# A graph network on one core: VectorE's half of the byte-to-bf16 casts written as a maximum over an axis of length one

## The chip, the cores and the metric

The kernel runs on one core of a Trainium2 chip. The metric is the device time of one execution in microseconds. In the text PE is TensorE, PEld its weight load, DVE is VectorE, ACT is ScalarE, POOL is GpSimd and SP is SyncE.

## The reference, cut to what matters

A graph has 12,500 nodes with 64 features and 212,500 edges sorted by target. Four layers follow each other, each one `x = x + layer(relu(layernorm(x)))`:

```python
edge_index = jnp.stack([src, dst])
h = relu(layernorm(x)); x = x + segment_sum(h[src] * W, dst)
h = relu(layernorm(x)); x = x + two SAGE convolutions, each segment_sum(x[src], dst) / count @ W_l.T + b + x @ W_r.T
h = relu(layernorm(x)); x = x + attention with a segment softmax over the edges' features
h = relu(layernorm(x)); x = x + segment_sum(h[dst] @ W.T + b, src) / count
```

The listing is shortened. What matters is that the sums over neighbours (one in the first layer, two in the second, one in the fourth) are all products of the same sparse matrix of edge counts, or of its transpose, with a table of 64 features per node. The layer with the softmax gathers rows instead.

## The kernel before, in words

**The products.** The kernel writes the edge counts as a dense matrix of bytes in DRAM (`cells`): T = 98 tiles of 128 output nodes, each with 107 blocks of 128 x 128 bytes. It multiplies this matrix four times, as p = 0, 1, 2 and 4 (p = 4 uses the transposed one). One tile is read in NC = 9 chunks of CK = 12 blocks, so 128 x 1536 bytes a chunk. SP loads a chunk into a ring of bytes (`raw`, line 928), one of two engines turns its bytes into bf16 in a second ring (`conv`, lines 266 to 276), and PE multiplies its 12 blocks (the last chunk of a tile has 11) with the table, which holds three bf16 terms for each fp32 value (line 1329). ACT's casts are line 1102, DVE's are line 276 itself, since `tensor_copy` is handed in as `copy`.

**Who casts what.** `owner` gives ACT every third chunk in product 0 and DVE the two others. In the other products they alternate. DVE thus has 588 of the 882 chunks of product 0 and 441 in each of the others.

**Order on DVE.** Each engine's program is one fixed order. In `conv_at(t, c)` DVE casts the chunk that lies LA0 = 3 (product 0) or LA1 = 8 chunks ahead of the chunk that PE works on by the program's count. Ring slots number 5 and 10, so a cast waits until PE has used the chunk 5 or 10 before it. After `conv_at` come, at given c, the sums of the tile before (`sums_out`, lines 558 and 559) and other work.

**Product 0** shares its time with a forward and a backward scan over the edges for the softmax. For t < 28 each tile carries five forward steps: PE makes edge features (line 1290), DVE scans them (line 571), ACT writes the result out by DMA. From t = 28 each tile carries two backward steps: scan (580) at c = 1 and 3, subtraction (586) at c = 2 and 4, ACT's exponential (1122) and load of maxima (1112), multiplication (592) at c = 4 and 6, and PE's transposes (1312, 1313) at c = 5 and 7. PE may start the features of a step only when DVE has scanned the step before, and they share two PSUM buffers.

**Products 1, 2 and 4** have, once in B7 = 7 tiles, a tail on DVE: after `sums_out` at c = 1 it makes the rows that PE transposes at c = 3 or 4 (lines 639 to 643 in product 1, 671 to 545 in product 2, 778 and 779 in product 4).

**The scatters.** POOL builds the two matrices with 3,328 indirect DMAs (line 823), one after the other: the first 1,664 before and during the start of product 0, then half of the rest at the start of product 1 and half at the start of product 2.

Of the kernel before, what the change touches and what calls it, by code (L numbers as in the profile page):

```python
# [78 lines left out]
def gnn_kernel(nc, x, first_row, first_dst, dst_blk, dst_cols, src_cols, src_keys, dst_keys, ea2, w0, w1, b1, w2, b2, wfcr, wfc,  # L79
# [3 lines left out]
    ALU = mybir.AluOpType  # L83
    ACT = mybir.ActivationFunctionType
    AX = mybir.AxisListType
    ds = bass.ds
    ctx = ExitStack()
    with ctx:
# [171 lines left out]
        def serial(p, t, c=0):  # L260
            return (ORD[p] * T + t) * NC + c
# [7 lines left out]
        def conv(eng, copy, me, p, q):  # L269
            ready, made, raw, ring, nu, nr = ring_of(p)  # L270
            if owner(p, q) != me:
                return
            eng.wait_ge(ready[q % nu], 16 * (q // nu + 1))
            if q >= nr:
                eng.wait_ge(used(p), q - nr + 1)
            copy(ring[:, q % nr, :], raw[:, q % nu, :]).then_inc(made[me], 1)  # L276

        def ends(p):
            return {0: (0, T * NC), 1: (0, 2 * T * NC), 2: (0, 2 * T * NC), 4: (2 * T * NC, 3 * T * NC)}[p]

        def ahead(p):
            return LA0 if p == 0 else LA1

        def conv_first(eng, copy, me, p):
            for q in range(ends(p)[0], ends(p)[0] + ahead(p)):
                conv(eng, copy, me, p, q)

        def conv_at(eng, copy, me, p, t, c):
            q = serial(p, t, c) + ahead(p)
            if q < ends(p)[1]:  # L290
                conv(eng, copy, me, p, q)
# [26 lines left out]
        def _(dve):  # L318
            V = nc.vector
            steps = [0]  # L320

            def link(ins):
                steps[0] += 1
                ins.then_inc(s_prep, 1)
                dve.wait_ge(s_prep, steps[0])
                return steps[0]
# [195 lines left out]
            third(3)  # L522
            link(V.memset(tab[1][:, 0:T, F3:TW], 1.0))

            def three(terms):
                return terms.rearrange("p (a c) -> p c a", a=3)

# [26 lines left out]
            def sums_out(p, t, counts=None):  # L554
                m, b = t // B7 % 2, t % B7
                dve.wait_ge(used(p), serial(p, t + 1))
                if counts is not None:
                    link(V.tensor_copy(counts, bank[t % 2][:, F3:WC]))
                V.tensor_reduce(aggs[:, m, b, 0:F], three(bank[t % 2][:, 0:F3]), AX.X, ALU.add).then_inc(read(p), 1)
                if b == B7 - 1:  # L560
                    dve.wait_ge(read(p), ORD[p] * T + t + 1)

            def fwd(st):
                h = st % 2
                dve.wait_ge(f_lg[st % 4], 32 * (st // 4 + 1))
                if st >= 2:
                    dve.wait_ge(f_st[h], 16 * (st // 2))
                dve.wait_ge(f_mm, st + 1)
                if st:
                    dve.wait_ge(f_scan, st)  # L570
                V.tensor_tensor_scan(f_pm[h], f_gate[st % 4], eh[h], f_pm[1 - h][:, SB - 1:SB], ALU.add, ALU.max).then_inc(f_scan, 1)  # L571

            def bwd_scan(st):
                h = st % 2
                dve.wait_ge(b_lg[h], 32 * (st // 2 + 1))
                if st:
                    dve.wait_ge(b_carry, st)
                    dve.wait_ge(b_sub, st)
                dve.wait_ge(b_max, st + 1)
                V.tensor_tensor_scan(mx[:, ::-1], b_gate[h][:, ::-1], eh[h][:, ::-1], carry[:, :], ALU.add, ALU.max).then_inc(b_scan, 1)  # L580
                dve.wait_ge(b_scan, st + 1)
                V.tensor_copy(carry[:, :], mx[:, 0:1]).then_inc(b_carry, 1)

            def bwd_sub(st):
                dve.wait_ge(b_mm, st + 1)
                V.tensor_tensor(b_pm[st % 3], eh[st % 2], mx, ALU.subtract).then_inc(b_sub, 1)  # L586

            def bwd_mul(st):
                dve.wait_ge(b_ex, st + 1)
                if st:  # L590
                    dve.wait_ge(b_full, st * NB)
                V.tensor_tensor(xe, eh[st % 2], b_pm[st % 3], ALU.mult).then_inc(b_xe, 1)

            def tail0(m):
                link(V.tensor_tensor(rows7(xs, m), rows7(xs, m), aggs[:, m % 2, :, 0:F], ALU.add))
                norm(rows7(xs, m), hrow[:, :, :])
                marks["tab", 1, m] = split(hrow[:, :, :], tab[1], m)

            dve.wait_ge(s_gate, 64)
            link(V.memset(f_pm[1], 0.0))  # L600
            conv_first(dve, V.tensor_copy, 1, 0)
            for t in range(T):
                st = (t - FWD_T) * 2
                for c in range(NC):
                    conv_at(dve, V.tensor_copy, 1, 0, t, c)
                    if c == 0 and t:
                        sums_out(0, t - 1, has[:, t - 1:t])
                        if t % B7 == 0:
                            tail0(t // B7 - 1)
                    if t < FWD_T:  # L610
                        if c % 2 == 0:
                            fwd(t * FWD_N + c // 2)
                    elif c == 1:
                        if st == 0:
                            dve.wait_ge(s_carry, 32)
                        bwd_scan(st)
                    elif c == 2:
                        bwd_sub(st)
                    elif c == 3:
                        bwd_scan(st + 1)  # L620
                    elif c == 4:
                        bwd_mul(st)
                        bwd_sub(st + 1)
                    elif c == 6:
                        bwd_mul(st + 1)
# [24 lines left out]

            def layer(p, tail, rest):
                if p != 2:
                    conv_first(dve, V.tensor_copy, 1, p)
                for t in range(T):
                    m = t // B7 - 1
                    for c in range(NC):
                        conv_at(dve, V.tensor_copy, 1, p, t, c)
                        if c == 1 and t:
                            sums_out(p, t - 1, aggs[:, m % 2 if t % B7 == 0 else t // B7 % 2, (t - 1) % B7, F:F1] if p == 4 else None)
                            if t % B7 == 0:  # L660
                                tail(m)
                        if c == 2 and m >= 0 and t % B7 == 1:
                            rest(m)
                sums_out(p, T - 1, aggs[:, (NBAT - 1) % 2, B7 - 1, F:F1] if p == 4 else None)
                tail(NBAT - 1)
                rest(NBAT - 1)

            layer(1, tail1, rest1)

            def tail2(m):  # L670
# [5 lines left out]
            def rest2(m):  # L676
# [3 lines left out]
                marks["rest", 1, m] = link(V.tensor_tensor(rows7(hk, m), cen[:, :, :], sq[:, :, :], ALU.add))  # L680

            layer(2, tail2, rest2)

            dve.wait_ge(s_dcol, 16)
# [50 lines left out]
            with dve.Fori(0, TURNS) as i:  # L735
                ga = hots(i, 0, load_last(dve, i * UT))
                for a in range(UT):
                    t, hb, a7 = i * UT + a, a // B7, a % B7
# [42 lines left out]
            def rest4(m):  # L781
                dve.wait_ge(t_free[2], 3 * (m + 1))
                link(V.tensor_tensor(cen[:, :, :], lin[:, :, 0:F], each(rs7[:, :]), ALU.mult))
                marks["rest", 2, m] = link(V.tensor_tensor(rows7(xs, m), rows7(xs, m), cen[:, :, :], ALU.add))

            layer(4, tail4, rest4)

        @block.gpsimd
# [726 lines left out]
```

## Time and profile before

| | |
|---|---|
| time, median of 3 runs | 13127.72 us (13115.98 to 13128.88) |
| the profiled execution, its own time | 13136.14 us |
| its span, first to last instruction | 13134.3 us |
| DVE busy | 4313.0 us, 33% |
| PE busy | 6145.6 us, 47% |
| POOL busy | 5175.3 us, 39% |
| casts on DVE (line 276) | 1911, busy 1825.8 us |
| casts on ACT (line 1102) | 1617, busy 2393.5 us |

Busy shares are means over stages that have different limits: the preparation (sorting, clearing), three stretches of scatters, product 0 with the scans, the dense parts of products 1, 2 and 4, and the layer of gathers. So a stage has to be read by itself. The granted TensorE clock is given as a share of full speed: 1.00 is 2.4 GHz and 0.50 is 1.2 GHz.

### The profile page before, as it was taken

The numbers are of one execution on the slowest core, as the hardware profiler recorded it, in microseconds if no ns is written. First come the engines' busy times: TensorE is split into PE (matmuls) and PEld (weight loads), VectorE is DVE, ScalarE is ACT, GpSimd is POOL, SyncE is SP. The second block draws the span as 40 slices with busy tenths as digits, with TensorE's granted clock in tenths as the row PEclk, the third lists the DMA queues.
The fourth block names the chain that finished last, engine by engine and source line by source line (L and its number), as shares of the span: only waits on it lengthen the run. The fifth ranks groups of instructions, "written<-read, shape, count | busy, mean of one in ns | idle before, by whom it ended". The sixth has DMA issues, their size and how long they took to land.

```text
span 13134.3 us, 135430 instructions
## 1 busy us (share of the span) xinstructions
PE 6145.6 (47%) x50938; PEld 5324.7 (41%) x50939; DVE 4313.0 (33%) x5302; ACT 3043.6 (23%) x2647; POOL 5175.3 (39%) x5056
## 2 busy tenths in 40 slices
PE   0011111117777776111599311299644443444999
PEld 0000000005556565000499300199633333333999
DVE  8800000006655555000255100055322222222555
ACT  0100000001344444000377200177400000000676
POOL 0167777770000000777300577600255555565000
PEclk8555555558999998555799655599866666666999
DMA  9940000008987666000366200166422222222565
GB/s 366 360 126 25 22 17 26 25 22 326 346 285 253 215 216 210 7 6 6 93 192 192 59 6 6 27 187 188 126 61 61 62 64 58 62 64 61 179 193 178
DMA packets 1352370, 1634.62 MB, mean 124 GB/s; under 512 B 288082, under 2 KB 1216339, under 8 KB 1351327
## 3 DMA queue, kind: packets, MB, share of 16 engines
q1 hardware_dynamic: 1041941, 1349.82, 32.2%
q10 hardware_dynamic: 148944, 219.91, 4.6%
q0 software_dynamic: 160896, 57.06, 2.5%
q8 instruction: 367, 6.01, 0.2%
q14 instruction: 222, 1.82, 0.0%
HBM read 1087.40 MB, written 538.71 MB: 124 GB/s over the span
## 4 chain that ended last, share of the span: by engine, by line
issue 44%; POOL 20%; PE 16%; another core or an unknown queue 13%; DVE 5%; ACT 1%; SPq 1%; DVEq 0%; DMA 0%; POOLq 0%; ACTq 0%
POOL cells L823 20%; PE pair L1329 14%; DVE u L355 2%; DVE u L356 1%; PE pair L1415 1%; SPq L997 0%; DVE u L716 0%; ACT u L1037 0%; POOL tab L830 0%; PE flip L1396 0%; PE flip L1446 0%; DVEq L699 0%; PE wide L1272 0%; PE flip L1389 0%
## 5 line engine op out<-in xcount | busy, mean ns | idle before, releaser
L1329 PE MATMUL pair<-tab,u 128*128 128x193 bf16 (+1 forms) x41944 | 4047.4, 251 | 3787.1 <-issue 3722.7
L1329 PEld LDWEIGHTS pair<-tab,u 128*128 128x128 bf16 x41944 | 3645.3, 99 | 4205.6 <-issue 4088.0
L823 POOL DMA_INDIRECT cells<-val,idx x3328 | 3547.9, 1066 | 1635.9 <-issue 1052.7
L1102 ACT ACTIVATE u<-u 128x1536 bf16<-128x1536 uint8 x1617 | 2393.5, 1482 | 5825.5 <-remote 2458.2
L276 DVE CAST u<-u 128x1536 bf16<-128x1536 uint8 x1911 | 1825.8, 959 | 4096.7 <-remote 2399.3
L880 POOL DMA_INDIRECT u<-zrows,stage x1664 | 1579.4, 949 | 2091.3 <-DMA zrows<-batch 945.9
L1415 PE MATMUL pair<-u 128*128 x4880 | 1133.8, 398 | 1625.7 <-DVE u L716 1395.5
L1415 PEld LDWEIGHTS pair<-u 128*128 128x128 f32 x4880 | 1032.0, 239 | 1721.9 <-issue 1718.7
L830 POOL DMA_INDIRECT tab<-trow,sel x36 | 38.8, 1079 | 3302.4 <-DMA trow<-tab 3292.6
L1290 PE MATMUL wide<-u,wbd 128*128 128x512 f32 (+1 forms) x1120 | 588.6, 644 | 905.2 <-DVE u L580 402.4
L571 DVE TENSOR_TENSOR_SCAN u<-u,wide 128x768 f32<-128x768 bf16 x140 | 253.8, 1813 | 1508.3 <-remote 1191.3
L1290 PEld LDWEIGHTS wide<-u,wbd 128*128 128x128 f32 x1120 | 243.6, 237 | 1161.6 <-issue 1105.1
L716 DVE TENSOR_TENSOR u<-wide,idx 128x512 f32<-128x512 f32 x610 | 404.8, 687 | 838.1 <-remote 541.6
L1099 ACT ACTIVATE sd<-var,epsc 128x7 f32<-128x7 f32 x14 | 4.2, 300 | 2768.8 <-DVE var L763 2768.8
L699 DVE TENSOR_TENSOR u<-u (+1 forms) x208 | 143.6, 691 | 1085.4 <-SPq L1011 905.4
L1312 PE MATMUL flip<-ident,u 128*128 128x128 f32 x840 | 252.7, 319 | 102.7 <-ACT u L1130 102.7
L580 DVE TENSOR_TENSOR_SCAN u<-u,carry,wide 128x768 f32<-128x768 bf16 x140 | 253.5, 1811 | 123.4 <-ACT wide L1112 119.8
L1122 ACT ACTIVATE u<-u 128x768 f32<-128x768 f32 x140 | 118.1, 844 | 671.9 <-DVE u L586 671.9
L1130 ACT ACTIVATE u<-flip 128x512 f32<-128x512 f32 x420 | 234.1, 591 | 127.0 <-PE flip L1313 127.0
L1312 PEld LDWEIGHTS flip<-ident,u 128*128 128x128 f32 x840 | 192.4, 229 | 129.3 <-ACT u L1130 129.3
L1313 PE MATMUL flip<-ident,u 128*128 128x128 f32 x840 | 235.6, 299 | 0.0
L355 DVE TENSOR_TENSOR u<-u 128x1024 f32<-128x1024 f32 x171 | 209.5, 1225 | 74.3 <-ACT u L1037 68.9
(191 smaller groups left out, 2272.8 us busy)
## 6 DMA issues: line engine op xcount, KB each, us to landing
u<-cells SPq DMA_DIRECT2D x3528, 192.0 KB
cells<-zt SPq DMA_DIRECT2D x196, 1728.0 KB, 16.2
u<-in_ea SPq DMA_DIRECT2D x280, 384.0 KB, 3.7
ex_d<-u ACTq DMA_DIRECT2D x280, 384.0 KB, 4.6
u<-ex_d SPq DMA_DIRECT2D x208, 512.0 KB
pm_d<-u ACTq DMA_DIRECT2D x140, 384.0 KB
u<-pm_d SPq DMA_DIRECT2D x140, 384.0 KB, 4.6
cells<-val,idx POOLq DMA_INDIRECT x3328
```

The lines of the kernel that those rows point to most:

```text
L276: copy(ring[:, q % nr, :], raw[:, q % nu, :]).then_inc(made[me], 1)
L355: kstep(V.tensor_tensor(y0, x0, x1, ALU.min))
L571: V.tensor_tensor_scan(f_pm[h], f_gate[st % 4], eh[h], f_pm[1 - h][:, SB - 1:SB], ALU.add, ALU.max).then_inc(f_scan, 1)
L580: V.tensor_tensor_scan(mx[:, ::-1], b_gate[h][:, ::-1], eh[h][:, ::-1], carry[:, :], ALU.add, ALU.max).then_inc(b_scan, 1)
L716: V.tensor_tensor(ohf[not first][:, k:k + CH // 2, :], base, dcol[:, ds(g * CH + k, CH // 2)].unsqueeze(2).to_broadcast([P, CH // 2, P]), ...
L823: return pool.indirect_dma_start(out=cells[i], out_offset=bass.IndirectOffsetOnAxis(ap=col.bitcast(u32), axis=0), in_=of, in_offset=None)
L880: pool.indirect_dma_start(out=ring3[:, slot, k, :], out_offset=None, in_=zrows, in_offset=bass.IndirectOffsetOnAxis(ap=stage[:, st, c:c + ...
L1102: return S.activation(to, of, ACT.Copy)
L1290: mm = M(eh[h][:, a:b], wbd[:, :], edges[:, a:b], start=True, stop=True)
L1312: TP(flip[w % 2][:, n * 2 * P:n * 2 * P + P], b_pm[st % 3][:, cols], ident[:, :])
L1329: mm = M(bank[t % 2][:, 0:width], ring[:, q % nr, (j - c * CK) * P:(j - c * CK + 1) * P], table[:, j, 0:width], start=j == 0, stop=j == TJ ...
L1415: mm = M(bank[a % 2][:, 0:F3], ohf[not first][:, k, :], exr[:, ds(g % XR, 1), k, :].rearrange("p o c -> p (o c)"), start=first and k == 0, ...
```

## The change

DVE's casts are no longer `tensor_copy` but a `tensor_reduce` with the operation maximum, over a last axis of length one that is added to the input. The result is the same bf16 values. ACT's casts, the owners, the rings and the order stay.

```diff
+            def cast(to, of):
+                return V.tensor_reduce(to, of.unsqueeze(2), AX.X, ALU.max)
+
...
-            conv_first(dve, V.tensor_copy, 1, 0)
+            conv_first(dve, cast, 1, 0)
...
-                    conv_at(dve, V.tensor_copy, 1, 0, t, c)
+                    conv_at(dve, cast, 1, 0, t, c)
...
-                    conv_first(dve, V.tensor_copy, 1, p)
+                    conv_first(dve, cast, 1, p)
...
-                        conv_at(dve, V.tensor_copy, 1, p, t, c)
+                        conv_at(dve, cast, 1, p, t, c)
```

## Rows read from the trace of the kernel before

**Rows 1.** Stages: length, busy PE, PEld, DVE, ACT, POOL, clock, DMA share, GB/s.

```profile
3000.00:3560.00 560.00, 433.19 (x3109) 330.30 (x3109) 380.06 (x373) 131.19 (x111) 0.00 (x0) 0.91 1.00 362
3560.00:5230.00 1670.00, 1186.66 (x9297) 996.22 (x9295) 973.19 (x1183) 746.59 (x900) 0.00 (x0) 0.91 0.72 239
...
6385.00:7330.00 945.00, 901.37 (x10376) 883.20 (x10377) 507.98 (x629) 668.45 (x507) 10.57 (x12) 0.98 0.61 183
...
12200.00:13134.00 934.00, 921.63 (x10695) 920.29 (x10693) 479.92 (x686) 662.52 (x476) 4.40 (x4) 0.99 0.61 187
```

**Rows 2.** DVE's casts in the three scatter stretches: length, DVE busy, clock, DMA, GB/s.

```profile
700.00:3000.00 2300.00, 42.06 (x44) 0.50 0.12 32
5255.00:6385.00 1130.00, 16.86 (x18) 0.50 0.04 6
7345.00:8440.00 1095.00, 17.40 (x17) 0.50 0.04 6
```

**Rows 3.** Groups of instructions: count, busy us, mean ns, idle before them.

```profile
L276 DVE CAST u<-u 128x1536 bf16<-128x1536 uint8 x1911 | 1825.8, 959 | 4096.7 <-remote 2399.3 <-PE pair L1329 1212.4 <-issue 375.5
...
L559 DVE TENSOR_REDUCE batch<-pair 128x64 f32<-128x192 f32 x392 | 138.9, 354 | 145.3 <-remote 75.3 <-PE pair L1329 33.8 <-issue 29.3
...
L640 DVE TENSOR_REDUCE u<-tab 128x448 f32<-128x1344 bf16 x14 | 21.8, 1555 | 0.5
```

**Rows 4.** Timeline of one backward tile, chosen rows: start, length, engine, instruction, idle before.

```profile
4399.88 0.16 DVE L558 COPY has<-pair 128x1 f32<-128x1 f32 x1 [4.03 <-PE pair L1329]
...
4400.35 0.95 DVE L276 CAST u<-u 128x1536 bf16<-128x1536 uint8 x1
...
4401.22 1.81 DVE L580 TENSOR_TENSOR_SCAN u<-u,carry,wide 128x768 f32<-128x768 bf16 x1
...
4403.14 0.96 DVE L276 CAST u<-u 128x1536 bf16<-128x1536 uint8 x1
...
4403.17 1.53 PE L1290 MATMUL wide<-u,wbd 128*128 128x512 f32 x4 [2.30 <-DVE u L580]
...
4404.73 0.96 DVE L586 TENSOR_TENSOR u<-wide,u 128x768 f32<-128x768 f32 x1 [0.64 <-PE wide L1290]
...
4409.36 2.90 PE L1290 MATMUL wide<-u,wbd 128*128 128x512 f32 x4 [2.62 <-DVE u L580]
...
4412.30 0.96 DVE L586 TENSOR_TENSOR u<-wide,u 128x768 f32<-128x768 f32 x1 [1.14 <-PE wide L1290]
...
4416.68 0.96 DVE L592 TENSOR_TENSOR u<-wide,u 128x768 f32<-128x768 f32 x1 [2.19 <-PE flip L1313]
...
4423.71 0.16 DVE L558 COPY has<-pair 128x1 f32<-128x1 f32 x1 [4.03 <-PE pair L1329]
```

**Rows 5.** Timeline of PE in another backward tile, first features.

```profile
4555.85 2.90 PE L1290 MATMUL wide<-u,wbd 128*128 128x512 f32 x4 [2.30 <-DVE u L580]
```

**Rows 6.** Timelines of scatters: after an ACT cast, around a DVE cast, around a reduce.

```profile
5606.09 1.21 POOL L823 DMA_INDIRECT cells<-val,idx  x1 [0.89 <-issue]
...
5637.51 0.96 DVE L276 CAST u<-u 128x1536 bf16<-128x1536 uint8 x1 [66.24 <-remote]
5637.70 1.60 POOL L823 DMA_INDIRECT cells<-val,idx  x1 [0.30 <-issue]
...
5639.69 1.91 POOL L823 DMA_INDIRECT cells<-val,idx  x1 [0.39 <-issue]
...
7909.31 1.09 POOL L823 DMA_INDIRECT cells<-val,idx  x1 [0.30 <-issue]
...
7909.75 0.36 DVE L559 TENSOR_REDUCE batch<-pair 128x64 f32<-128x192 f32 x1 [29.34 <-issue]
```

**Rows 7.** Timelines of products 1 and 2: a steady cast, then PE at both tails.

```profile
6761.83 0.96 DVE L276 CAST u<-u 128x1536 bf16<-128x1536 uint8 x1 [1.05 <-PE pair L1329]
...
6767.28 0.98 PE L1366 MATMUL flip<-ident,u 128*128 128x128 f32 x7 [0.63 <-DVE u L640]
...
8860.66 0.95 PE L1389 MATMUL flip<-ident,batch 128*64 128x128 f32 x7 [2.54 <-DVE batch L545]
```

## The prediction

> **What bounds the kernel now.** I read the page's 40 slices first, to cut the span into stages; then the table of stages, to see which resource is full in each; then the timeline inside each stage, to see what a cast stands in front of. The table shows four kinds of stage in which casts run. In the forward part of product 0 the DMA engines are full, share 1.00 at 362 GB/s. In its backward part nothing is full: DVE is busy 973 of 1670 us, PE 1187, DMA 0.72. That is the mark of a chain that passes from engine to engine. In products 1 and 4 PE is the bound, with 901 of 945 and 922 of 934 us, and DVE is busy about half of the time [rows 1]. In the three scatter stretches, together 4525 us, the clock is 0.50 and only 44 + 18 + 17 = 79 DVE casts run [rows 2]. POOL issues its scatters there one after another with 0.30 us between them [rows 6], so POOL sets when these stretches end. The layer of gathers has no casts.
>
> **What one cast will cost.** The trace has no reduce of 1536 elements, but two others that fix a line. 192 elements take 354 ns and 1344 take 1555 ns, so 1152 elements more cost 1201 ns, 1.043 ns each, and the fixed part is 154 ns [rows 3]. The second gives out 448 results and the first 64, so results cost nothing that shows. For 1536 elements this gives 0.154 + 1.602 = 1.756 us, against 0.959 for the cast [rows 3]: +0.80 us, 1911 times, 1.52 ms more DVE work. The lower bound is no change in length, if the chip runs a reduce over one element like a copy; for the upper bound see the last rival. The next DVE instruction starts 0.87 us after the start of a 0.95 us cast [rows 4], so a reduce holds the engine for about 1.67 us. The Trainium skill (page "VectorE: DVE Perf Modes", section "The TRN2 errata") gives 58 cycles plus one cycle an element at 0.96 GHz for SBUF to SBUF. That would be an estimate of 1.66 us and a backward term, below, of some 50 us instead of 62. The rows' fixed part is larger, and the measurement decides.
>
> **Backward part, 70 tiles (t = 28 to 97).** One tile takes 4423.71 - 4399.88 = 23.83 us. The chain, in order: PE ends the tile, DVE sums, the cast of c = 1 at 4400.35, at once the scan at 4401.22, PE's features at 4403.17, the subtraction at 4404.73, ACT's exponential and maxima, the second scan, PE's second features at 4409.36, and from there chunks, transposes and chunks on PE until the tile ends [rows 4]. The six casts of a tile stand differently on it:
> - c = 1: between the sums and the scan, nothing covers it. +0.80.
> - c = 2: starts at 4403.14; with 1.67 us the subtraction can start at 4404.81 instead of 4404.73. +0.08, as 0.64 us of idle time covers the rest.
> - c = 4: in front of the multiplication; the subtraction behind it has 1.14 us of idle time, and 0.80 fits.
> - c = 5: the next instruction waits 2.19 us for PE. Hidden.
> - c = 7 and 8: 1.60 together, and the next sums wait 4.03 us. Hidden. These casts are for chunks that PE reaches a tile later.
>
> Behind the late scan stand, on DVE, everything of the tile, and on PE the features; both are on the chain, so nothing gives it back. The term is 70 x 0.88 = 62 us. Seven-tile tails come on top of ten of these tiles and don't change it.
>
> **Forward part.** 146 casts would cost at most 146 x 0.80 = 117 us if all lay bare, and nothing if the full DMA engines cover them. DVE is busy 380 of 560 us and has room for 117 more [rows 1]. At a share of 1.00 the stage must take what the bytes take, so I choose near nothing, 6 us, and keep both ends.
>
> **Products 1, 2, 4, dense part.** DVE's steady casts start each 0.96 + 1.05 = 2.01 us, two chunks of PE [rows 7]. 1.67 us fits, with 0.34 to spare each time. So about 1270 casts that grow by 1.0 ms in sum cost nothing by themselves; their cover is the 1.05 us in which DVE waits for PE. The work that DVE does apart from casts in product 1 (508 us less 441 - 18 = 423 casts of 0.96 leaves 102 of 945 us [rows 1, 2]) raises DVE with 423 x 1.67 to about 810 of 945: close, not full. Bare are the tails. At tile t, t a multiple of 7, one cast stands between PE's last chunk and the sums, and PE waits for the tail: 0.63 us in product 1, 2.54 in product 2 [rows 7]. Where t is even the cast is released by the last chunk itself and all of +0.80 shows. Where it is odd it starts one chunk (0.92 us, 11 blocks) sooner, and shows 1.67 - 0.92 = 0.75. Product 2: 13 tails x 0.78 = 10 us. Product 1: in seven of thirteen PE waits now and pays 0.80, in the others some 0.35 us of cover is left and they pay 0.4: 8 us. Product 4's tail is two instructions on 7 columns and PE shows no wait for it: 0, at most 13 x 0.8 = 10 us.
>
> **Scatter stretches, the gain.** PE is not hindered by a longer cast here: the DVE cast waited 66.24 us for its data. But POOL is. A scatter takes up to 1.09 us; the one that overlaps a DVE cast takes 1.60, and the gap behind it is 0.39 instead of 0.30. The next takes 1.91. That one starts after the cast has ended, at the time of the chunk load that the cast released, and a load after an ACT cast costs POOL about 0.7 us as well (gap 0.89, then 1.21) [rows 6]. So 0.5 to 0.7 us belong to DVE's cast itself, and up to 0.82 + 0.60 = 1.4 to both. Does a reduce do the same? Where a scatter meets L559's reduce of 0.36 us it stays at 1.09 [rows 6]; that reads PSUM, so it is near but not the same. The Trainium skill (page "SBUF — State Buffer", section "Who interferes with whom") says that copies and casts in their two-port modes lock ports that DVE shares with GpSimd, and that a reduce never does. By it the relief is certain; by the rows alone it is likely. I take 0.55 x 79 = 43 us off. Bounds: 1.4 x 79 = 111 off, or, if the reduce blocks POOL for its whole length, 0.80 x 79 = 63 on.
>
> **Sum.** 62 + 6 + 8 + 10 - 43 = +43 us on the profiled execution's own 13136, which is 13179. The median of the runs is 8 us lower, so 13171; I say 13172.
>
> **Rivals.**
> - *No relief for POOL*: the stall of 1.60 comes from something that a reduce does too. Then +86 (13214) without relief, up to +149 (13277) if it blocks longer. For it: no reduce from SBUF meets a scatter. Chance 0.16.
> - *A second slow stretch of PE*: the four features matmuls take 1.53 us at clock 1.00 and 2.90 at half of it; at present usually the second set of a tile is slow, after 2.62 us of idle PE, and the first, after 2.30, rarely [rows 4, 5]. The change makes the first gap 3.1 and the second 2.7. If both are slow in the 60 tiles without a tail, 60 x 1.37 = 82 more: +125 (13253). Against it: where the first set is slow now, the second usually is not. Chance 0.10.
> - *The slow stretch moves into waiting*: a longer period shifts where the low clock falls. If it costs about 0.9 us less a tile it pays for the longer cast, and the sum is -19 (13109), within 0.2%. Chance 0.10.
> - *Faster*: the same mechanism to its end, the low clock leaves the features altogether. 60 x 1.37 = 82 off, sum -39 (13089). It decides from 69 us off, 50 of 60 tiles. Chance 0.08. Another 0.05 for a relief of 1.4 us a cast together with part of this.
> - *The change does nothing*: a reduce over one element runs at the cast's 0.96 us. 0 (13128). Chance 0.04.
> - *The reduce is far slower*: two cycles an element would make 3.36 us, 31.5 x 3.27 = 103 us of casts for seven tiles that now take about 945 x 31.5 / 423 = 70, and with the rest of its work DVE bounds three products: some 40 us for each of 40 dense groups of seven tiles, 1.6 ms more. The 448 results at no cost speak against it. Chance 0.03.
>
> **How the numbers follow.** My forecast has 0.44. A measurement of this kernel tells 0.2%, 26 us, from no change. The likeliest case spreads from 13145 to 13215, by the forward part's few tens of us and the relief of 0.4 to 0.8 a cast; 0.06 of it lies within 26 us. Slower: 0.38 + 0.16 + 0.10 + 0.03 = 0.67. Same: 0.06 + 0.10 + 0.04 = 0.20. Faster: 0.13. The range leaves out the far slower reduce, the fastest and the largest blocking: 13100 to 13275; the likeliest case's own is 13145 to 13215.
>
> **What would show it.** Line 276 as TENSOR_REDUCE at 1.75 us; backward tiles at 24.7 us, with the scan 0.8 us later behind the sums; PE's wait at L1366 and L1389 up by 0.8; scatters of 1.60 us at DVE's casts gone, and the three stretches shorter by some 24, 10 and 9 us; DMA share still 1.00 in the forward part; products 1, 2 and 4 otherwise unchanged. Wrong would make it: a cast of another length, features at half clock more or less often, or DVE late in the forward part.

## The result, and the profile after

The changed kernel takes 13208.51 us (median of 8 runs, 13196.09 to 13220.48) against 13122.68 us (median of 8, 13100.14 to 13136.35) for the kernel before. The ratio is 1.0066, with a 95% interval of 1.0055 to 1.0077. So it is 86 us slower, 0.66%. The profiled execution took 13206.06 us and has a span of 13204.3 us.

The groups of instructions of the changed kernel (columns as in [rows 3]). The group L276 is now L526:

```profile
L526 DVE TENSOR_REDUCE u<-u 128x1536 bf16<-128x1536 uint8 x1911 | 3308.7, 1748 | 3075.9 <-remote 2567.2
L826 POOL DMA_INDIRECT cells<-val,idx x3328 | 3549.0, 1066 | 1636.8 <-issue 1053.4
```

The reduce takes 1.748 us, and the line drawn through two other reduces had given 1.756. DVE works 1.48 ms more, and 1.4 ms of that costs nothing. The question is where the 86 us came from.

The table of stages of the changed kernel (length, then busy us of PE, PEld, DVE, ACT and POOL, granted clock, DMA share, GB/s). It shows the forward part of product 0, its backward part, then products 1, 2 and 4 without their scatter stretches. [rows 1] has the stages of before, cut a little wider:

```profile
3005.90:3500.10 494.20, 370.79 (x2665) 275.39 (x2663) 421.46 (x306) 94.10 (x66) 0.00 (x0) 0.94 1.00 359
3500.10:5267.00 1766.90, 1233.45 (x9718) 1048.93 (x9718) 1326.44 (x1228) 773.15 (x939) 0.00 (x0) 0.91 0.71 238
6432.00:7360.00 928.00, 891.41 (x10281) 873.82 (x10281) 817.25 (x617) 660.49 (x497) 1.10 (x2) 0.98 0.62 184
8528.00:9485.00 957.00, 894.12 (x10208) 878.82 (x10207) 823.19 (x652) 643.66 (x479) 0.96 (x1) 0.96 0.59 173
12282.00:13195.00 913.00, 913.00 (x10651) 912.85 (x10649) 806.24 (x678) 659.95 (x471) 0.00 (x0) 1.00 0.64 189
```

With every stage cut at the same events in both traces (the sums of a tile on DVE, the first and last scatter), the two profiled executions compare like this:

| stage, us | before | after | difference | term of the prediction |
|---|---|---|---|---|
| start to the end of tile 27, product 0 | 3471.7 | 3500.1 | +28 | +6 |
| backward part, tiles 28 to 97 | 1746.3 | 1767.2 | +21 | +62 |
| three scatter stretches | 2380.7, 1138.0, 1138.6 | 2380.4, 1138.5, 1139.1 | +1 | -43 |
| product 1, from last scatter to last sums | 915.0 | 928.1 | +13 | +8 |
| product 2, the same | 933.0 | 956.8 | +24 | +10 |
| product 4 | 914.7 | 913.4 | -1 | 0 |
| gathers (no casts) | 2809.3 | 2797.3 | -12 | none |

The gathers vary from 2779 to 2812 us over the runs of this study in which they were not touched, so -12 is spread between executions. The first scatter stretch lies inside the first row; the other rows follow each other. Without the gathers they add up to +86 us, which is also the difference of the medians. With the gathers, and some 4 us less in the hand-overs between stages, the two profiled executions differ by 70 us.

The tile of the backward part in the changed kernel, its DVE rows and PE's first features:

```profile
4419.31 1.74 DVE L526 TENSOR_REDUCE u<-u 128x1536 bf16<-128x1536 uint8 x1
4420.97 1.80 DVE L583 TENSOR_TENSOR_SCAN u<-u,carry,wide 128x768 f32<-128x768 bf16 x1
...
4422.92 1.53 PE L1293 MATMUL wide<-u,wbd 128*128 128x512 f32 x4 [3.09 <-DVE u L583]
...
4424.56 0.95 DVE L589 TENSOR_TENSOR u<-wide,u 128x768 f32<-128x768 f32 x1
```

Against [rows 4] the scan starts 1.66 us after the cast instead of 0.87, and PE's idle time ahead of its features is 3.09 instead of 2.30. The first step of the chain went as forecast. Yet an ordinary tile takes 24.10 us on average instead of 23.85, not 24.7.

The features matmuls (line 1290, now 1293), over the backward part, first of before and then of after:

```profile
L1290 PE MATMUL wide<-u,wbd 128*128 128x512 f32 (+1 forms) x560 | 300.7, 675 | 402.4 <-DVE u L580 402.4
```

```profile
L1293 PE MATMUL wide<-u,wbd 128*128 128x512 f32 (+1 forms) x560 | 270.7, 616 | 434.3 <-DVE u L583 434.3
```

PE idles 32 us longer, and is busy 30 us less with the same 560 matmuls. There are two sets of four features matmuls in a tile. Leaving out the ten tiles behind a tail, 56 sets took over 2.2 us before (a set at full clock takes 1.53, one at half clock 2.90 [rows 4]), and 31 after: first sets 11 and then 25, second sets 45 and then 6.

PE at a tail of product 1, then at two tails of product 2 that follow each other:

```profile
6552.15 0.98 PE L1369 MATMUL flip<-ident,u 128*128 128x128 f32 x7 [1.42 <-DVE u L643]
...
8932.31 0.95 PE L1392 MATMUL flip<-ident,batch 128*64 128x128 f32 x7 [3.34 <-DVE batch L548]
8933.10 3.77 PE L1332 MATMUL pair<-tab,u 128*128 128x192 bf16 x24
...
9002.07 1.70 PE L1392 MATMUL flip<-ident,batch 128*64 128x128 f32 x7 [2.72 <-DVE batch L548]
9003.57 2.90 PE L1332 MATMUL pair<-tab,u 128*128 128x192 bf16 x24
```

The waits of [rows 7] were 0.63 and 2.54: +0.79 and +0.80. But in product 2 the 24 matmuls behind the wait now take 3.77 us, where in the kernel before they take 2.17 behind 2.54 us of idle time. Over the whole of product 2, PE's waits alternate between 2.54 and 2.72 us before and between 3.34 and 2.72 after: at every other tail DVE waited for ACT's square root anyway (1.46 us before, 0.66 after), and the late sums only shorten that wait. Matmuls at half clock follow behind PE's wait at 2 of the first 13 tails before and at all 13 after. Where the wait is 3.34 the 24 matmuls take about 3.8 for 2.17 us; where it is 2.72, the transposes take 1.70 for 0.95 and the 24 matmuls some 2.9. At these the wait itself is as long as before, and why the clock now falls there no run shows.

Scatters around a reduce, POOL and DVE:

```profile
5636.84 1.09 POOL L826 DMA_INDIRECT cells<-val,idx  x1 [0.30 <-issue]
5638.24 1.09 POOL L826 DMA_INDIRECT cells<-val,idx  x1 [0.30 <-issue]
5639.64 1.79 POOL L826 DMA_INDIRECT cells<-val,idx  x1 [0.30 <-issue]
5641.74 1.80 POOL L826 DMA_INDIRECT cells<-val,idx  x1 [0.30 <-issue]
...
5638.04 1.75 DVE L526 TENSOR_REDUCE u<-u 128x1536 bf16<-128x1536 uint8 x1 [62.65 <-remote]
```

The scatter at 5638.24 lies wholly inside the reduce and takes 1.09, not 1.60 as beside the cast in [rows 6]. Two long ones follow at the reduce's end, when the chunk's load is released. So the scatter of 1.60 is gone, but hardly any time is: in [rows 6] the two slow scatters start at 5637.70 and 5639.69, and the next one follows in this row of the kernel before:

```profile
5641.90 0.96 POOL L823 DMA_INDIRECT cells<-val,idx  x1 [0.31 <-issue]
```

The two took 4.20 us together, where two steady ones take 2.80. Beside the reduce the two long ones take 4.20 us as well (5639.64 to 5641.74 + 1.80 + 0.30). Added up over the casts of the three stretches, the scatters around a DVE cast lose some 62 us against a pace of 1.40 before and some 57 beside the reduces. The three stretches are as long as before to within 1 us.

### The profile page after: what moved, and what is told of

It reads as the page before. It is cut to its first block, busy times and chain, and to the rows that moved or that the text cites. A ratio compares the mean times of both kernels' runs of the same rounds, so it can differ in the third digit from the quotient of the medians.

```text
span 13204.3 us, 135430 instructions
## 1 busy us (share of the span) xinstructions
PE 6156.1 (47%) x50938; PEld 5343.3 (40%) x50939; DVE 5764.6 (44%) x5302; ACT 3041.7 (23%) x2647; POOL 5177.5 (39%) x5056
## 4 chain that ended last, share of the span: by engine, by line
issue 44%; POOL 20%; PE 16%; another core or an unknown queue 13%; DVE 5%; ACT 1%; SPq 1%; DVEq 0%; DMA 0%; POOLq 0%; ACTq 0%
POOL cells L826 20%; PE pair L1332 14%; DVE u L355 2%; DVE u L356 1%; PE pair L1418 1%; SPq L1000 0%; ACT u L1040 0%; DVE u L719 0%; PE flip L1399 0%; POOL tab L833 0%; PE flip L1449 0%; PE flip L1392 0%; PE wide L1275 0%; DVEq L702 0%
## 5 line engine op out<-in xcount | busy, mean ns | idle before, releaser
L526 DVE TENSOR_REDUCE u<-u 128x1536 bf16<-128x1536 uint8 x1911 | 3308.7, 1748 | 3075.9 <-remote 2567.2
L1293 PE MATMUL wide<-u,wbd 128*128 128x512 f32 (+1 forms) x1120 | 553.8, 609 | 923.8 <-DVE u L583 434.3
```

Source lines behind the costliest of these rows:

```text
L526: return V.tensor_reduce(to, of.unsqueeze(2), AX.X, ALU.max)
L1293: mm = M(eh[h][:, a:b], wbd[:, :], edges[:, a:b], start=True, stop=True)
```

## The experiments

Ratios are against the kernel before, run beside each on the same chip. Where a difference in us stands with a ratio it is the ratio's; that of the medians can lie some 10 us from it. Stage lengths are from each run's trace, cut as in the table above.

**The reduce in product 0 alone.**

```diff
-                    conv_first(dve, cast, 1, p)
+                    conv_first(dve, V.tensor_copy, 1, p)
...
-                        conv_at(dve, cast, 1, p, t, c)
+                        conv_at(dve, V.tensor_copy, 1, p, t, c)
```

> The reduce in product 0 only, the copy in products 1, 2 and 4. Theory A (the cost lies where a cast stands on a chain): in product 0 both parts pay as in the changed kernel, the forward part about +26 us and the backward part about +21, no other stage moves: +47 us over the kernel before, 0.36%. Rival B (each cast costs its share, wherever it stands, 588 of 1911): +26 us, 0.20%. Rival C (the clock takes the backward part's price back): forward +26, backward within 5 us of before, +30 in all.

Measured: ratio 1.0055 (1.0041 to 1.0069). Tile 27 ends at 3502 us, the backward part takes 1767.4, and products 1 and 2 take 914.6 and 935.6, as before. By the stages that is +51 us, 0.39%; the ratio gives 72 us and its interval leaves 51 out, so some 20 us are not placed. Rival B (a share for each cast, 0.20%) and rival C fall. Product 0 pays over half of the price with less than a third of the casts.

**The reduce in products 1, 2 and 4 alone.**

```diff
-            conv_first(dve, cast, 1, 0)
+            conv_first(dve, V.tensor_copy, 1, 0)
...
-                    conv_at(dve, cast, 1, 0, t, c)
+                    conv_at(dve, V.tensor_copy, 1, 0, t, c)
```

> The reduce in products 1, 2 and 4 only, the copy in product 0. Theory A: only the tails pay, product 1 +10 to 13 us, product 2 +24, product 4 nothing: +36 us over before, 0.27%. In product 2 PE's wait at the tail is 0.8 longer, and the 24 matmuls behind it take 3.8 instead of 2.2 us at half clock. Rival B (each of 1323 casts costs its share of the whole): +60 us. If tails cost only their 0.8 us each: +20.

Measured: ratio 1.0023 (1.0012 to 1.0034), 30 us. Product 1 takes 927.3 us, product 2 954.7 and product 4 913.5: +12, +22 and -1. That is as theory A had it; the share rival's 60 us, 0.46%, falls. Tails that cost only their 0.8 us each (+20) fall by the stages, which give +33.

**Casts behind the scan.** The changed kernel with the casts of c = 1 and 2 moved within DVE's order.

```diff
+                    late = t >= FWD_T and c in (1, 2)
+                    if not late:
+                        conv_at(dve, cast, 1, 0, t, c)
...
                     elif c == 6:
                         bwd_mul(st + 1)
+                    if late:
+                        conv_at(dve, cast, 1, 0, t, c)
```

> The changed kernel, and in the backward part the casts of c = 1 and 2 stand behind the scan and behind the subtraction on DVE, so the first is off the path and the second fills the 1.7 us before the next scan. Theory A (chain): tiles without a slow clock go from 23.2 to 22.4 us, the backward part loses up to 56 us against the changed kernel, which gives about +30 over before. Rival C (the period is set by where PE's slow clock falls): the tiles return to 23.9 us as before the change, backward -20, +65 over before. Forward part and tails stay as in the changed kernel.

Measured: ratio 1.0001 (0.9991 to 1.0011): a reorder of two casts a tile takes back the whole price of the change. The backward part takes 1665.4 us, 102 less than in the changed kernel and 81 less than before. DVE's rows of one tile:

```profile
4412.46 1.80 DVE L583 TENSOR_TENSOR_SCAN u<-u,carry,wide 128x768 f32<-128x768 bf16 x1
...
4414.38 1.75 DVE L526 TENSOR_REDUCE u<-u 128x1536 bf16<-128x1536 uint8 x1
4416.05 0.95 DVE L589 TENSOR_TENSOR u<-wide,u 128x768 f32<-128x768 f32 x1
4416.91 1.74 DVE L526 TENSOR_REDUCE u<-u 128x1536 bf16<-128x1536 uint8 x1
4418.71 1.81 DVE L583 TENSOR_TENSOR_SCAN u<-u,carry,wide 128x768 f32<-128x768 bf16 x1
```

The scan now starts right behind the sums, and the second reduce fills the time in which DVE waited 1.71 us for ACT. I had expected 0.8 us a tile, up to 56 us in all, from taking the price off; in the fastest tiles, which went from 23.16 to 21.50 us, the whole cast of 1.67 comes off. The shorter gap, 1.43 us, also leaves no first set of features slow (0, after 25), and 11 second ones. Rival C falls.

**Casts behind the tail.** The changed kernel with the casts of c = 0 and 1 behind sums and tail where t is a multiple of 7, in products 1, 2 and 4.

```diff
+                        held = t and t % B7 == 0 and c < 2
+                        if not held:
+                            conv_at(dve, cast, 1, p, t, c)
...
+                        if held and c == 1:
+                            conv_at(dve, cast, 1, p, t, 0)
+                            conv_at(dve, cast, 1, p, t, 1)
```

> The changed kernel, and in products 1, 2 and 4 the casts of c = 0 and 1 stand behind sums and tail on DVE where t is a multiple of 7. Theory A: sums start at PE's last chunk, 0.75 to 1.67 us sooner, so PE's wait at the tail of product 1 goes to nothing and in product 2 falls below its size of before; product 1 -15 us, product 2 -25 to -35 with the clock kept, so +40 over before. Rival: the late casts starve PE after the tail and the gain is eaten: +86 as the changed kernel.

Measured: ratio 1.0036 (1.0022 to 1.0051). Product 1 takes 911.3 us (928.1 in the changed kernel), product 2 934.0 (956.8) and product 4 912.4. PE at a tail of product 2:

```profile
8907.83 0.95 PE L1397 MATMUL flip<-ident,batch 128*64 128x128 f32 x7 [1.72 <-DVE batch L548]
8908.62 2.17 PE L1337 MATMUL pair<-tab,u 128*128 128x192 bf16 x24
```

The wait is 1.72 instead of 3.34 us, and the 24 matmuls are back at 2.17; so it is at all six tails of this kind. At the seven others the wait is still 2.72, and matmuls at half clock still follow at six of them. So product 2's +24 was two things, longer waits (0.80 at every other tail, 5 us) and the half clock behind all of them, about 1.5 us a tail (the other 19). This run takes the half clock back at the tails whose wait it shortens. PE's waits at the first 13 tails of product 1 are gone, and no stage got longer by the late casts.

**PE kept busy with zeros.** The changed kernel, then the kernel before, with matmuls of zeros into a free bank of PSUM ahead of both waits for a scan (28 and 24 of them, 20 and 24 in the kernel before). Nothing reads what they write.

```diff
+            def warm(st, n):
+                pe.wait_ge(b_free, st * NB)
+                for _ in range(n):
+                    M(flip[0][:, 0:F3], zb[:, 0:P], zb[:, 0:F3], start=True, stop=True)
...
                     elif c == 1:
+                        warm(st, 28)
                         bwd_features(st)
                     elif c == 3:
+                        warm(st, 24)
                         bwd_features(st + 1)
```

> The changed kernel, and in the backward part PE multiplies zeros, 28 matmuls of 192 columns ahead of the first wait for a scan and 24 ahead of the second, in place of idle gaps of 3.1 and 2.7 us. Theory A (the four features matmuls run at half clock because PE idled before them): all sets take 1.53 us instead of a mean of 2.11 and 1.64, tiles go to 23.2 us, backward -0.7 x 70 = -45 us against the changed kernel. Rival (the low clock falls regardless of the gaps): no change or a little slower.

> The kernel before with the same zero matmuls, 20 and 24. Theory A: features fall from means of 1.74 and 2.39 us to 1.53, tiles from 23.85 to about 22.4, backward -85 us, 0.65% faster than before. The difference between this run and the changed kernel with zeros is then the bare price of the reduce in the backward part, 0.75 to 0.88 us a tile, 52 to 62 us, with forward part and tails on top (another 65). Rival: no change against before.

Measured: 1.0037 (1.0023 to 1.0050) for the changed kernel with zeros, and 0.9943 (0.9929 to 0.9956) for the kernel before with zeros: 75 us faster. Backward parts of 1718.7 and 1662.5 us. The features of each, in this order:

```profile
L1293 PE MATMUL wide<-u,wbd 128*128 128x512 f32 (+1 forms) x560 | 227.4, 531 | 178.9 <-DVE u L583 178.7
```

```profile
L1290 PE MATMUL wide<-u,wbd 128*128 128x512 f32 (+1 forms) x560 | 227.4, 531 | 163.0 <-DVE u L580 162.9
```

Both take the same 227.4 us now. Measured by that, the low clock cost the kernel before 73 us in the features and the changed one 43. The backward parts became shorter by somewhat more, 84 and 48 us. Between these two kernels the reduce costs 56.2 us in the backward part, 0.80 us a tile. That is the bare price, with the clock alike in both.

**Forward casts to ACT.** The changed kernel; in the first 28 tiles of product 0 ACT casts two chunks of three.

```diff
-            return (0 if q % 3 == 0 else 1) if p == 0 else q % 2
+            if p == 0:
+                return (1 if q % 3 == 1 else 0) if q < FWD_T * NC else (0 if q % 3 == 0 else 1)
+            return q % 2
```

`nth` counts accordingly.

> The changed kernel, and for the first 28 tiles of product 0 ACT casts two chunks of three and DVE one. Theory A (DVE, 85% busy and in order, holds back the forward scans, and DMA has room): forward part from 3500 back to 3465 us or less on the span's clock, -30 against the changed kernel. Rival (the DMA engines bound the forward part and the 29 us come from elsewhere): no change there.

Measured: ratio 1.0055 (1.0041 to 1.0069). The forward part alone, from the seventh tile on, in the table of stages:

```profile
3007.10:3477.30 470.20, 370.04 (x2673) 279.33 (x2670) 322.23 (x245) 184.93 (x128) 0.00 (x0) 0.93 1.04 378
```

The same stretch takes 468 us before the change, at 378 GB/s and a share of 1.03, and 494 in the changed kernel, at 359. With ACT's help it takes 470 us at 378 GB/s again, though tile 27 ends at 3477 us and not at 3465 or less as expected. So DVE had held the transfers back, although a share of 1.00 looked as if they were full. The kernel as a whole shows less of it than the 24 us: the backward part took 13 us more in this execution (1779.7), with 34 first sets of features slow instead of 25. Nine more slow sets at 1.37 us are that difference; why they came is open.

**Four copies for one.** The kernel before, with DVE's casts of the scatter stretches done four times.

```diff
+            if me == 1 and (p == 0 and q < 72 or p == 1 and q < 36 or p == 2 and T * NC <= q < T * NC + 36):
+                for _ in range(3):
+                    copy(ring[:, q % nr, :], raw[:, q % nu, :]).then_inc(s_again, 1)
+                    again[0] += 1
+                    eng.wait_ge(s_again, again[0])
             copy(ring[:, q % nr, :], raw[:, q % nu, :]).then_inc(made[me], 1)
```

> The kernel before, and each DVE cast that runs in a scatter stretch is done four times in a row, so some 79 x 3 = 237 further copies of 0.96 us. Theory A (the stall of a scatter by a DVE cast is made up by POOL's faster pace behind it, 1.26 instead of 1.40 us a scatter, since something behind POOL paces the stretch): the three stretches stay at 2380, 1138 and 1138 us within 5 us. Rival R (a cast costs POOL 0.55 us for good): 237 x 0.55 = 130 us more over the three, about 70, 30 and 30.

Measured: ratio 0.9870 (0.9852 to 0.9888): 1.3% *faster* with more work. The stretches take 2433.9, 1154.1 and 1149.8 us, 80 longer. Theory A, no more than 5 us, fails, and rival R's 130 is too much: where copies stand close together POOL makes up only a part of the stalls. But product 0 did its first tiles at some 32 us each, where the kernel before needs 355 us for one. The stages from 700 to 1000 and 1200 to 2900 us, with four copies and then before:

```profile
700.00:1000.00 300.00, 173.78 (x1005) 119.51 (x1005) 252.79 (x254) 36.23 (x26) 210.64 (x144) 0.78 0.84 270
1200.00:2900.00 1700.00, 240.78 (x607) 80.63 (x607) 70.10 (x60) 20.75 (x14) 1312.41 (x1220) 0.50 0.09 23
```

```profile
700.00:1000.00 300.00, 50.22 (x182) 22.86 (x183) 20.57 (x18) 7.30 (x5) 193.02 (x200) 0.53 0.30 92
1200.00:2900.00 1700.00, 240.39 (x606) 80.71 (x607) 72.66 (x63) 20.75 (x14) 1310.38 (x1214) 0.50 0.09 24
```

Read the counts: while POOL issues 144 scatters in 300 us PE does 1005 matmuls, and where it issues 200, PE does 182. What PE waits for in the slow stretches is put down as "issue", so for nothing that the profile shows. From q = 72 on the copies are single again, and both kernels crawl alike.

**Three reduces and a copy.** The same, but the three extra operations are reduces.

```diff
-                    copy(ring[:, q % nr, :], raw[:, q % nu, :]).then_inc(s_again, 1)
+                    nc.vector.tensor_reduce(ring[:, q % nr, :], raw[:, q % nu, :].unsqueeze(2), AX.X, ALU.max).then_inc(s_again, 1)
```

> The kernel before, and each DVE cast that runs in a scatter stretch has three reduces of the same data ahead of it, 5.2 us of reduce a cast, where the run with four copies had 2.9 us of further copies and came out 1.3% faster because POOL was slowed and PE went on at 32 us a tile. Theory N (a reduce doesn't stall POOL): scatters meet no 1.6 us, the early tiles stay at 355 us each, no gain, time within 0.3% of before. Rival R (DVE work of any kind stalls POOL, or it is the later SP loads that count): the same gain as with copies, early tiles below 50 us, about 12950.

Measured: ratio 1.0010 (0.9999 to 1.0020); the first tiles take 355.7 us each and the stretches 2377.9, 1138.4 and 1138.9. POOL beside three reduces and the copy behind them:

```profile
5386.50 5.33 DVE L280 TENSOR_REDUCE u<-u 128x1536 bf16<-128x1536 uint8 x3 [57.43 <-remote]
5387.56 0.96 POOL L830 DMA_INDIRECT cells<-val,idx  x1 [0.30 <-issue]
5388.82 0.95 POOL L830 DMA_INDIRECT cells<-val,idx  x1 [0.30 <-issue]
5390.08 0.96 POOL L830 DMA_INDIRECT cells<-val,idx  x1 [0.30 <-issue]
5391.34 0.95 POOL L830 DMA_INDIRECT cells<-val,idx  x1 [0.31 <-issue]
5391.86 1.19 DVE L283 CAST u<-u 128x1536 bf16<-128x1536 uint8 x1
5392.60 1.28 POOL L830 DMA_INDIRECT cells<-val,idx  x1 [0.30 <-issue]
```

Four scatters pass under the reduces at their shortest, 0.95 to 0.96 us; the first that meets the copy takes 1.28, and the copy itself 1.19 instead of 0.96. Theory N holds. The Trainium skill (page "SBUF — State Buffer", section "Who interferes with whom") says that a cast in a two-port mode and GpSimd shut each other out and that a reduce never contends for the shared ports. This trace agrees for the reduce. For the cast it shows a delay on both sides, 0.32 us on POOL and 0.23 us on DVE. The chunk's load is issued in the time of that scatter too; in the run with four copies the scatter at 5162.18 us takes 1.69 us under two copies with no load issued beside it.

**A pause on POOL.** The kernel before; after each scatter POOL fills 128 columns of a spare tile twice, or once.

```diff
                     put(i, idx[i][:, c:c + 1], val[:, c:c + 1]).then_inc(scat[g % INFL], 16)
+                    for _ in range(2):
+                        pool.memset(idle[:, :], 0.0).then_inc(s_idle, 1)
+                        idled[0] += 1
+                        pool.wait_ge(s_idle, idled[0])
```

> The kernel before, and POOL fills 128 columns twice after each scatter, some 0.6 us, so the scatters start each 1.9 us as they did beside four copies. Theory P (PE gets its instructions when the scatters are paced slower): tiles of product 0 take 30 to 40 us from the start, product 0 ends at about 3700 instead of 5218 us, products 1 and 2 gain too, and the kernel takes 10.5 to 11.5 ms. Rival L (it is DVE's lock that frees PE, not the pace): tiles stay at 355 us and more, and the kernel is 3328 x 0.6 = 2000 us slower.

> The kernel before with one fill of 128 columns on POOL after each scatter in place of two. Two fills made the scatters start each 2.02 us instead of 1.40 and the kernel 1.94 ms faster, with POOL as the bound of products 0, 1 and 2. Theory P (PE starves only while the scatters' queue stays full, which a pace of some 1.65 us already avoids): tiles of product 0 take 27 to 31 us from the start and the kernel takes 9.9 to 10.5 ms. Rival T (the pace must be slower than that): early tiles go back to 300 us and more, and the kernel takes 13 ms or more.

Measured: two fills 11179.63 us, ratio 0.8518 (0.8501 to 0.8535); one fill 10325.54 us, ratio 0.7884 (0.7861 to 0.7906), so 21% faster than the kernel before. The page's slices of the kernel with one fill (each digit a tenth of the slice, 40 slices of 258 us):

```profile
PE   0116666666666699960199950034444444448999
...
POOL 0047777777777588877788877755555655651000
PEclk8558888888888899985599975567666666669999
```

The runs of ones and zeros in PE under a busy POOL, at the head of the page of before and twice later, are gone. In numbers, the stretch from 1200 to 2900 us and one in product 1 with one fill:

```profile
1200.00:2900.00 1700.00, 1092.24 (x7883) 896.45 (x7884) 866.92 (x983) 565.10 (x652) 1342.34 (x1966) 0.83 0.69 233
3650.00:4170.00 520.00, 517.41 (x6006) 509.39 (x6004) 296.04 (x362) 384.55 (x293) 426.27 (x522) 1.00 0.68 191
```

PE does 7883 matmuls where it did 606, and product 1 runs with PE 517 of 520 us busy while POOL scatters. Scatters start each 1.73 us on average between 1300 and 2300 us, 2.00 with two fills, and 1.40 before. Product 0 ends at 3593 us (4024 with two fills, where I had expected 3700, and 5218 before). Product 1 is done in 925 us, and POOL then needs 566 us more for its scatters; the last scatter of all starts at 6629 us. So POOL bounds products 1 and 2 now, and in product 0 its last scatter starts only 67 us ahead of the end. The times and the tiles are as theory P had them in both expectations. Whether a share of the gain comes from something other than the pace, for instance from POOL's fills as such, was not tried; the run with four copies reached the same without fills, in its first tiles.

**Orders and zeros together**, on the kernel before: both reorders with copies, zeros of 12 and 24, and 16 ahead of product 2's tail (only the last is shown):

```diff
             def turns2(m):
+                for _ in range(16):
+                    M(wide[:, 0:F3], zb[:, 0:P], zb[:, 0:F3], start=True, stop=True)
```

> The kernel before (copies), with the casts of c = 1 and 2 behind scan and subtraction in the backward part, the casts of c = 0 and 1 behind the tail in products 1, 2 and 4, and zero matmuls on PE ahead of the waits for the scans (12 and 24) and for product 2's tail (16). Theory A (each is a part of the chains in which the change paid): backward tiles at 22.4 - 0.87 = 21.5 us, 23.85 before, so -160 us; tails -20 to -30: 12940 to 12960, 1.3% faster. Rival (reordering only moves the waits to other steps): -80, as zeros alone gave.

Measured: 12969.2 us, ratio 0.9876 (0.9860 to 0.9893), a little less than expected. The backward part takes 1603.9 us, 142 less than before, with tiles of 21.57 us on average; products 1 and 2 take 909.3 and 925.3 us, 14 less together, not 20 to 30. Theory A holds in the main. It was not run together with the pause; my guess is that less of it would show there, since POOL bounds the products in that kernel.

## Why the prediction was right, and which steps were not

The direction and the range held: 13208.5 lies in 13100 to 13275. The sum was +43 and the result +86, twice as much, because four terms were off, of both signs. That 13208.5 still lies well inside the range is in part luck: the backward term was too high by about as much as the forward part and the tails were too low.

- **The price of one cast**: right. 1.748 us measured, 1.756 from two other reduces; the scan follows 1.66 us after its start, 1.67 forecast.
- **The backward chain, "70 x 0.88 = 62 us"**: the mechanism and the bare size were right. With the clock held up by zeros the reduce costs 56 us there, 0.80 a tile (the 0.08 of c = 2 does not show). In the changed kernel itself it costs 21. The step that failed is the silent one, that the features' slow sets stay as they are. The rival "the slow stretch moves into waiting" came half true: slow sets fell from 56 to 31 and the features from 300.7 to 270.7 us, which is 30 of the 35 us between 56 and 21. The rival of a second slow stretch did not come: after a gap of 3.09 us the first set was slow 25 times, but then the second almost never (6).
- **The forward part, "at a share of 1.00 the stage must take what the bytes take, so I choose near nothing, 6 us"**: wrong, +28. DVE went to 421 of 494 us busy, and the DMA engines moved 359 instead of 378 GB/s while their share still read 1.00. That a late scan makes its write late, and so holds the transfers back, is the reading I give it. Giving ACT the casts brought 470 us and 378 GB/s back.
- **The tails, 8 and 10 us**: product 1 paid 13; each seven tiles take 0.72 or 0.79 us more, at odd and at even tails, where I had 0.4 and 0.80. Product 2 paid 24, and the step that failed is "13 tails x 0.78" in both factors: only every other tail waits 0.80 longer, since at the others ACT's square root covers the cast, and matmuls at half clock follow behind all of them, about 1.5 us a tail, which I had not priced. Product 4 paid nothing, right.
- **POOL's relief, "0.55 x 79 = 43 us off"**: wrong, by the whole 43 us. Its premise is right as far as it goes: a scatter under a cast is stalled and one wholly under a reduce is not (1.09 us, or 0.95 under three reduces in a row). Two steps behind it failed. First, the time lost around one cast hardly falls: 1.40 us over two scatters with the cast in [rows 6] and 1.40 us at the reduce's end, where the chunk's load is released. Second, such stalls don't add up to the stretch: behind one POOL runs some ten scatters at 1.26 us each instead of 1.40, as the rows beside reduces show, so something behind it paces the steady 1.40. What that is no row names. The stretches stay at 2380, 1138 and 1138 us; only 240 further copies in them, close together, made them 80 us longer. The rival "no relief for POOL" gave 13214 and its reason holds by half: the 1.60 us went, the time lost did not. That its +86 is the measured +86 is luck, as the errors of the other terms cancel.
- **The other rivals**: the reduce at the speed of a copy, and the far slower one, fell by the first row of the profile. That the low clock leaves the features altogether came only in the runs with zeros.

So the prediction's number was too low by 43 us: the relief that was none (+43), forward (+22) and tails (+19), against the backward part (-41). Of that -41 the clock gave 30, the bare price was 6 less than forecast, and 5 are not placed.

## What to carry to other kernels

An operation that takes twice as long is free wherever its engine waits anyway, so cost it where it stands in its engine's order, between a wait that ends and the instruction that somebody waits for. There, move it before you shorten it: two reordered casts took back the whole price of the change. Where two engines hand work to and fro, sum the chain twice, with TensorE's matmuls at either clock: here, gaps of 2.3 to 3.1 us were followed by matmuls at half speed at some times and not at others. A DMA share of 1.00 alone does not show that transfers are the bound; compare GB/s. And if PE idles on "issue" at clock 0.50 while POOL issues scatters back to back, try first to slow the scatters down: here it was worth 21%.

## What the runs showed of the hardware that was not expected

- While POOL issued indirect DMAs each 1.40 us, PE got through one matmul in some 2.8 us (606 in 1700 us) with "issue" as its wait, while DVE was busy 73 of the 1700 us, ACT 21 and the DMA engines 9%. At 1.73 us on average between scatters it did 7883 in the same 1700 us. That instructions reach PE too slowly behind the scatters' own traffic is a guess; the runs show that PE works where scatters are slowed, by four copies or by fills, and not where three reduces leave their pace alone, but not by which way.
- A DVE copy and an indirect DMA's issue on POOL delay each other in both directions (1.60 for 1.09 us on POOL, 1.19 for 0.96 on DVE). Scatters wholly under a reduce of the same data, as in the rows above, keep their 1.09 us, or 0.95 in the faster pace behind a stall.
- More DVE work made the kernel faster: 229.5 us of repeated copies brought 1.3%. That it did so by slowing POOL is borne out by the runs with a pause and by the one with reduces, which slowed nothing and gained nothing.
